# Covariance attention over 16 images: loops written out, and PE's order of blocks and projections changed

**Profiler page.** How to read it: one execution, slowest core, us unless ns; L and a number is a source line. 1 busy time by engine, 2 the same in 40 slices (tenths; PEclk the granted TensorE clock), 3 DMA queues, 4 the chain that set the end, 5 groups by cost and what they waited for, 6 DMA issues and landing times.

```text
span 1290.9 us, 18487 instructions
## 1 busy us (share of the span) xinstructions
PE 1026.8 (80%) x7392; PEld 343.9 (27%) x7392; DVE 573.5 (44%) x603; ACT 343.8 (27%) x458; POOL 454.0 (35%) x383
## 2 busy tenths in 40 slices
PE   5897978859798797788869769797786788869775
PEld 1323222212322223132222212222232222222211
DVE  1254545516455253453525425354352453626433
ACT  1232323213222232222313213232231222313233
POOL 0152534404344152342414315253241442415347
PEclk9899999979989798899999989999898899989988
DMA  9999999999999999999999999999999999999979
GB/s 391 422 399 426 425 426 426 425 425 426 425 426 427 427 422 426 407 424 426 425 427 423 426 402 415 426 426 425 420 425 426 385 420 426 426 427 417 427 300 380
DMA packets 73997, 538.22 MB, mean 417 GB/s; under 512 B 8224, under 2 KB 8384, under 8 KB 8384
## 3 DMA queue, kind: packets, MB, share of 16 engines
q1 hardware_dynamic: 39168, 285.23, 53.0%
q0 software_dynamic: 34560, 251.67, 46.5%
q10 hardware_dynamic: 192, 0.13, 0.0%
HBM read 268.57 MB, written 268.44 MB: 416 GB/s over the span
## 4 chain that ended last, share of the span: by engine, by line
DMA 46%; PE 31%; DVE 11%; issue 8%; ACT 3%; SPq 0%; POOLq 0%; POOL 0%; DVEq 0%; ACTq 0%
DMA out_dram<-ring 33%; DMA ring<-in_x_dram 13%; PE ps_out L302 13%; DVE ring L445 9%; PE ps_y L277 7%; PE ps_t L260 6%; PE ps_s L267 3%; ACT t_sb L366 2%; PE ps_s L315 1%; DVE tT L436 1%; PE ps_s L309 1%; ACT t_sb L388 1%; SPq L194 0%; ACT t_sb L386 0%; DVE t_sb L465 0%
## 5 line engine op out<-in xcount | busy, mean ns | idle before, releaser
L445 DVE SCALAR_TENSOR_TENSOR ring<-ps_out,weights_sb,ring 128x1024 f32<-128x1024 f32 x376 | 468.6, 1273 | 272.3 <-PE ps_out L302 271.1
L227 POOL TENSOR_TENSOR ring<-ring,shift 128x1024 f32<-128x1024 f32 x120 | 282.2, 2352 | 613.4 <-ACT shift L381 613.4
L302 PE MATMUL ps_out<-y_sb,v_sb 32*128 32x512 f32 x2048 | 351.7, 671 | 129.6 <-DVE ring L445 95.3
L260 PE MATMUL ps_t<-ring,weights_sb 128*32 128x512 f32 x2048 | 260.2, 617 | 75.1 <-DMA ring<-in_x_dram 67.4
L277 PE MATMUL ps_y<-ring,weights_sb 128*32 128x512 f32 x2048 | 286.8, 639 | 0.0
L436 DVE STREAM_TRANSPOSE tT<-t_sb 128x512 f32<-128x512 f32 x128 | 91.2, 713 | 387.9 <-ACT t_sb L366 360.6
L366 ACT ACTIVATE t_sb<-ps_t,weights_sb 128x512 f32<-128x512 f32 x128 | 88.0, 687 | 451.6 <-PE ps_t L260 451.6
L302 PEld LDWEIGHTS ps_out<-y_sb,v_sb 32*128 32x128 f32 x2048 | 102.5, 190 | 376.7 <-DVE ring L445 289.0
L236 POOL DMA_DIRECT2D out_dram<-ring x240 | 132.5, 552 | 186.7 <-DVE ring L445 178.1
L267 PE MATMUL ps_s<-tT 128*128 128x129 f32 x1024 | 156.2, 298 | 28.9 <-DVE tT L436 28.9
L267 PEld LDWEIGHTS ps_s<-tT 128*128 128x128 f32 x1024 | 131.0, 200 | 145.4 <-DVE tT L436 74.7
(11 more groups left out here) (25 smaller groups left out, 50.9 us busy)
## 6 DMA issues: line engine op xcount, KB each, us to landing
ring<-in_x_dram SPq DMA_DIRECT2D x256, 1024.0 KB, 10.6
out_dram<-ring POOLq DMA_DIRECT2D x240, 1024.0 KB, 30.3
out_dram<-ring SPq DMA_DIRECT2D x16, 1024.0 KB, 5.4
weights_sb<-in_weights_dram ACTq DMA_DIRECT2D x1, 98.0 KB, 5.2
w_sb<-in_w_wT_dram ACTq DMA_DIRECT2D x1, 32.0 KB, 5.6
```

The costliest lines, as they stand in the source:

```text
L227: pool.tensor_tensor(block_x, block_x, shift_of(image, n, r), ALU.add).then_inc(shift_added, 1)
L260: mm = pe.matmul(ps_t[q * IC:(q + 1) * IC, :], theta_sb[:, k, :], chunk(image, n, k, q), start=(k == 0), stop=(k == KB - 1))
L302: mm = pe.matmul(ps_out[:, k, c, :], v_sb[rows, bass.ts(k, P)], y_sb[rows, n % 2, :], start=True, stop=True)
L445: dve.scalar_tensor_tensor(out=block_x, in0=ps_out[:, k, :, :], scalar=w_bias[:, k:k + 1], in1=block_x, op0=ALU.add, op1=ALU.add).then_inc ...
```

**Starting point.**

| what | value |
|---|---|
| time, median of 3 | 1293.4 us (1292.98 to 1293.84) |
| the profiled execution's own time | 1292.84 us |
| its span | 1290.9 us |
| PE, DVE, POOL, ACT busy, share of the span | 80%, 44%, 35%, 27% |
| DMA | 538.22 MB, mean 417 GB/s |
| DMA rate in the best and the worst of 40 slices | 427 GB/s, 300 GB/s |
| mean granted TensorE clock | 0.947 of full |

**Task.**

```python
xf = x.reshape(b, c, m)                                   # 16, 256, 16384, float32
g_x = einsum('ic,bcm->bim', g_w, xf) + g_b                # 32 rows
t = einsum('ic,bcm->bim', theta_w, xf) + theta_b          # 32 rows
mu = mean(t, axis=-1)
sigma = (einsum('bim,bjm->bij', t, t) / m - mu[:, :, None] * mu[:, None, :]) / sqrt(32)
attn = softmax(sigma, axis=-1)
y = einsum('bij,bjm->bim', attn, g_x)
out = einsum('ci,bim->bcm', w_w, y) + w_b + xf
```

**Modification.** All loops over images are written out, so every wait has a constant. `MADE` holds, for each block, how many blocks its engine will have made then. PE expands both halves of channel block 0, then projects (both channel blocks of it) and takes the moments, then expands both halves of channel block 1. ps_out now has a pair of banks for each half instead of each channel block. DVE has half 0 of each, and, in images 0 to 14, half 1 of channel block 0. In the last image it has half 1 only in the first unit and in the last one.

```diff
-    ROUNDS = HALVES
-    DVE_BLOCKS, ACT_BLOCKS = 3, 1
-    FREE = 2
+    def by_vector(image, n, k, half):
+        if half == 0:
+            return True
+        if image < LAST_IMAGE:
+            return k == 0
+        return n == 0 and k == 0 or n == LAST and k == 1
+
+    FREE = 1
...
-        ps_out = ctx.enter_context(nc.psum_tensor("ps_out", [P, KB, 2, CHUNK], fp32))
+        ps_out = ctx.enter_context(nc.psum_tensor("ps_out", [P, HALVES, 2, CHUNK], fp32))
...
+            def store_last(n, k):
+                sp.wait_ge(out_added, MADE[LAST_IMAGE, n, k, 0])
+                sp.wait_ge(out_added if by_vector(LAST_IMAGE, n, k, 1) else shift_added, MADE[LAST_IMAGE, n, k, 1])
+                sp.dma_start(out_blocks[LAST_IMAGE, :, k, bass.ts(n, TILE)], ring[:, slot(LAST_IMAGE, n, k)])\
+                    .then_inc(last_stored[n * KB + k], 16)
...
-            def expand(image, n, r):
+            def expand(image, n, k):
...
-                for k in range(KB):
...
+                for half in range(HALVES):
+                    if units(image, n, k) > 0:
+                        before = *unit(units(image, n, k) - 1), half
+                        pe.wait_ge(out_added if by_vector(*before) else wy_copied, MADE[before])
                     for c in range(2):
-                        q = 2 * half_of(k, r) + c
+                        q = 2 * half + c
                         rows = slice(q * IC, (q + 1) * IC)
-                        mm = pe.matmul(ps_out[:, k, c, :], v_sb[rows, bass.ts(k, P)], y_sb[rows, n % 2, :],
+                        mm = pe.matmul(ps_out[:, half, c, :], v_sb[rows, bass.ts(k, P)], y_sb[rows, n % 2, :],
                                        start=True, stop=True)
-                    mm.then_inc(wy_done[k], 1)
+                    mm.then_inc(wy_done[half], 1)
...
             def both_phases(image):
-                later = after(image)
                 for n in range(TILES):
-                    for r in range(ROUNDS):
-                        expand(image, n, r)
-                        if n + 2 < TILES:
-                            project(image, n + 2, r)
+                    expand(image, n, 0)
+                    if n + 2 < TILES:
+                        for k in range(KB):
+                            project(image, n + 2, k)
                     if n > LAG:
-                        moments_of(later, n - LAG - 1)
+                        moments_of(image + 1, n - LAG - 1)
+                    expand(image, n, 1)
                     if n >= LAG:
-                        theta(later, n - LAG)
+                        theta(image + 1, n - LAG)
...
-            with pe.Fori(0, CYCLES) as c:
-                for j in range(CYCLE):
-                    both_phases((c, j))
+            for image in range(LAST_IMAGE):
+                both_phases(image)
             for n in range(TILES):
-                for r in range(ROUNDS):
-                    expand((CYCLES, 0), n, r)
+                for k in range(KB):
+                    expand(LAST_IMAGE, n, k)
                     if n + 2 < TILES:
-                        project((CYCLES, 0), n + 2, r)
+                        project(LAST_IMAGE, n + 2, k)
...
             def add_out(image, n):
                 for k in range(KB):
-                    for r in range(ROUNDS):
-                        if k == 1 and r in act_rounds(image):
-                            continue
...
+                    for half in range(HALVES):
+                        if by_vector(image, n, k, half):
+                            x_of = block_of(image, n, k, half)
+                            dve.wait_ge(wy_done[half], units(image, n, k) + 1)
```

More of the change, by code:

```diff
@@ L30, in covariance_attention_kernel @@
     SLOTS = 24
-    CYCLE = 3
-    LOADS_A_CYCLE = CYCLE * UNITS // SLOTS
-    CYCLES = IMAGES // CYCLE
     LAG = 2
     LAST = TILES - 1
-    assert KB == 2 and HALVES == 2 and CYCLES * CYCLE == IMAGES - 1 and CYCLE * UNITS % SLOTS == 0
-    ROUNDS = HALVES
-    DVE_BLOCKS, ACT_BLOCKS = 3, 1
-    FREE = 2
[L48 to L55, removed]
@@ L57, in count @@
-    def count(image, an_image, n):
-        return image[0] * (CYCLE * an_image) + (image[1] * an_image + n)
-    def tiles(image, n):
[L61 to L88, removed]
+    LAST_IMAGE = IMAGES - 1
+    assert KB == 2 and HALVES == 2
+    def by_vector(image, n, k, half):
[4 more added lines that the diff above has]
+        return n == 0 and k == 0 or n == LAST and k == 1
@@ new lines, in covariance_attention_kernel @@
+    FREE = 1
+    MADE = {}
+    dve_made = act_made = FREE
+    for image in range(IMAGES):
+        for n in range(TILES):
+            for k in range(KB):
+                for half in range(HALVES):
+                    if by_vector(image, n, k, half):
+                        dve_made += 1
+                    else:
+                        act_made += 1
+                    MADE[image, n, k, half] = dve_made if by_vector(image, n, k, half) else act_made
+    def tiles(image, n):
+        return image * TILES + n
@@ L90, in slot, with units @@
+    def units(image, n, k):
+        return tiles(image, n) * KB + k
     def slot(image, n, k):
-        return (image[1] * UNITS + n * KB + k) % SLOTS
+        return units(image, n, k) % SLOTS
     def marks(image, n, k):
-        return image[0] * (16 * LOADS_A_CYCLE) + 16 * ((image[1] * UNITS + n * KB + k) // SLOTS + 1)
+        return 16 * (units(image, n, k) // SLOTS + 1)
     def unit(u):
-        i, rest = divmod(u, UNITS)
-        return (i // CYCLE, i % CYCLE), rest // KB, rest % KB
+        return u // UNITS, u % UNITS // KB, u % KB
@@ L173, in covariance_attention_kernel @@
         y_ready = sem("y_ready")
-        wy_done = [sem(f"wy_done{k}") for k in range(KB)]
+        wy_done = [sem(f"wy_done{half}") for half in range(HALVES)]
         out_added = sem("out_added")
@@ L182, in spare, with shift_of, block_of @@
             return (IMAGES * UNITS + n) % SLOTS
-        def shift_of(image, n, r):
-            return ring[:, spare(n), bass.ts(r, PAIR)] if is_last(image) else shift[:]
+        def shift_of(image, n, k):
+            return ring[:, spare(n), bass.ts(k, PAIR)] if image == LAST_IMAGE else shift[:]
+        def block_of(image, n, k, half):
+            return ring[:, slot(image, n, k), bass.ts(half, PAIR)]
         block = ctx.enter_context(nc.Block())
@@ L193, in load @@
                 s = slot(image, n, k)
-                sp.dma_start(ring[:, s], x_blocks[number(image), :, k, bass.ts(n, TILE)]).then_inc(x_loaded[s], 16)
+                sp.dma_start(ring[:, s], x_blocks[image, :, k, bass.ts(n, TILE)]).then_inc(x_loaded[s], 16)
+            def store_last(n, k):
[3 more added lines that the diff above has]
+                    .then_inc(last_stored[n * KB + k], 16)
             for u in range(SLOTS):
@@ L205, in _ @@
                 for k in range(KB):
[L206 to L209, removed]
+                    store_last(n, k)
             for s in range(SLOTS):
-                sp.wait_ge(stored[s], 16 * (((IMAGES - 1) * UNITS - 1 - s) // SLOTS + 1))
+                sp.wait_ge(stored[s], 16 * ((LAST_IMAGE * UNITS - 1 - s) // SLOTS + 1))
             for u in range(UNITS):
@@ L216, in _, with add_shift, store @@
         def _(pool):
+            def add_shift(image, n, k):
+                made = MADE[image, n, k, 1]
+                x_of = block_of(image, n, k, 1)
+                pool.wait_ge(wy_copied, made)
+                pool.tensor_tensor(x_of, x_of, shift_of(image, n, k), ALU.add).then_inc(shift_added, 1)
+            def store(image, n, k):
+                s = slot(image, n, k)
+                pool.wait_ge(out_added, MADE[image, n, k, 0])
+                pool.wait_ge(out_added if by_vector(image, n, k, 1) else shift_added, MADE[image, n, k, 1])
+                pool.dma_start(out_blocks[image, :, k, bass.ts(n, TILE)], ring[:, s]).then_inc(stored[s], 16)
             pool.memset(ident[:], 0.0).then_inc(zeroed, 1)
@@ L222, in _ @@
             pool.memset(shift[:], 0.0).then_inc(shift_added, FREE)
[L224 to L239, removed]
+            for image in range(IMAGES):
                 for n in range(TILES):
-                    add_shift(image, n, 0)
                     for k in range(KB):
-                        store(image, n, k)
-            for n in range(TILES):
-                for r in range(ROUNDS):
-                    add_shift(LAST_IMAGE, n, r)
+                        if not by_vector(image, n, k, 1):
+                            add_shift(image, n, k)
+                        if image < LAST_IMAGE:
+                            store(image, n, k)
         @block.tensor
@@ L253, in theta @@
             def theta(image, n):
-                if not (n == 0 and is_first(image)):
+                if tiles(image, n) > 0:
                     pe.wait_ge(t_copied, tiles(image, n))
@@ L271, in project @@
             def project(image, n, k):
```

(104 more changed lines are left out.)

13 lines of the change are left out of this document (7 added, 6 removed).

**After the run.** The edit hardly moved the run time (-0.19%).

The changed kernel takes 1290.26 us (median of 22 runs, 1288.57 to 1296.43) against 1292.69 us of the kernel before in the same comparison (22 runs, 1291.26 to 1298.22). The ratio is 0.9981, 95% interval 0.9972 to 0.9990: 2.4 us faster, where 9.0 us were forecast. The profiled execution took 1289.75 us, with a span of 1288.0 us. Images are counted from 0 to 15.

The account below looks back on a forecast made before the run. The prediction took the DMA, busy nearly throughout with a full rate of about 426 GB/s, as the bound. 1293.4 - 5.5 (loops) - 1.0 (order) - 2.5 (end) = 1284.4 us; range 1279.0 to 1290.5 us, 8 times in 10.

Parts of the forecast that it names:

- Four stalls of PE, 23.6 us, cost about 5.5 us through the dips behind them: At the loop's four returns: PE idles 23.6 us, mostly hidden behind queued transfers; writing loops out wins an estimated 5.5 us.
- The mechanism of the stalls: Before PE's first expansion: four waits without a profiled cause stand where the loop goes back; written-out code has no return.
- The new order flattens the dip at 70 us, 1 us: After each attention: both halves of the first channel block precede a projection, so stores go earlier; about 1 us less.
- The last image's first store earlier and the last addition on DVE, 2.5 us: Last image: second addition begins about 2.3 us earlier, last block's second half goes to DVE; 2.5 us counted.
- The strongest way to the other side, more fetch stalls and a starved tail, 1298 us: Straight code stalls engines on fetches more often, ACT and POOL starve the tail: about 1298 us; slower had chance 0.04.
- The two terms of the order and the end together: Block order after each attention, 1.0 us, and the last image's end, 2.5 us, were to be gained.
- Direction: Whole kernel: faster by over 0.2% with chance 0.88, within 0.2% 0.08, slower 0.04.

**Why the prediction was wrong.**

The main cause of the outcome: between the first stores of images 1 and 14 the pace of this kernel is set by one of the 16 DMA engines that is late, and the change does not touch it. Each transfer lands in sixteen parts, one for each engine, and counts as landed with the last. By the last parts of its stores an image takes 80.09 us in the kernel before and 80.07 us in the kernel after, with and without the stalls. With all computation left out, loads and stores alone keep their engines in step and take 78.54 us an image and 1263.98 us in all. Adding to them some 14,300 PE instructions on a constant tile, which no transfer waits for, made one engine 15.8 us late and the whole 1278.84 us long. So the lateness comes with the instructions that run beside the transfers, and both kernels run nearly the same ones (7392 matmuls in each); how these hold one engine up is not shown. What the change gained, it gained mostly outside these images: of the 3.0 us between the two profiled executions 2.3 us lie in image 0, 0.3 us in the 13 images and 0.4 us at the end.

- **"Four stalls of PE, 23.6 us, cost about 5.5 us through the dips behind them": wrong, and this is the step that failed.** The stalls went (7.8 us of such idle time left, none over 0.5 us), but with the loops alone written out the kernel took 1294.99 us against 1292.97 us, ratio 1.0015 (0.9999 to 1.0030): no gain. With four pauses of PE, 22 us together, put back into the kernel after, the 13 images that hold them took 1040.7 us instead of 1040.9. The error was to take a dip in the rate of 16 engines together as time lost. It is lost only if the engine that ends last has it. Here the ones that were ahead had it: at the three returns with a dip behind them the first part of the next store came 11.9, 12.3 and 14.6 us behind the one before it in place of 4.9, the last part 5.0, 5.6 and 5.1 us behind in place of 5.0. In hindsight the profile of before had the sign: 0.06 of the DMA busy, at 27 GB/s, from 1242 to 1246 us, one engine alone at work.
- **The mechanism of the stalls** was read rightly as tied to the loop's return: they vanish when the loop is written out. The Trainium skill, page "Runtime: NRT & Kernel Launch", section "Instruction fetch mechanics", states that a taken branch whose target is outside the fetched window has to wait for a fetch. The trace agrees: PE stands idle for 5.6 to 6.0 us at each of the four returns, and in each of these idle times a fetch packet of 16 KB begins (at 282.6, 521.5, 761.2 and 1003.0 us). By that page this is a reason to write loops out; here it was worth no time.
- **"The new order flattens the dip at 70 us, 1 us": right in place, too small in size.** The rate in that window rose from 281 to 336 GB/s, and the last part of image 0's fourth store landed at 78.8 us instead of 81.3. The engines are still nearly in step there, so they all gain: 2.3 us stood at image 1's first store in the two profiled executions (142.7 against 145.0). The profile of the kernel after with pauses added, which has the same instructions up to there, shows only 0.5 us (144.4), so this term varies from execution to execution.
- **"The last image's first store earlier and the last addition on DVE, 2.5 us": mis-sized.** The store was issued 4.6 us earlier, at 1242.15 in place of 1246.72 us. But 2.4 us of that lead stood already when the late engine had stored the image before, at 1244.2 us after and 1246.6 us before. And the lead did not last: the second unit's second half now goes through ACT and POOL, whose addition takes 2.4 us, and its store was issued 5.2 us behind the first (2.3 us in the kernel before), so only 1.7 us earlier than before. From the end of the image before to the end of the span it took 44.3 us before and 43.8 us after: 0.5 us in place of 2.5.
- **The strongest way to the other side, more fetch stalls and a starved tail, 1298 us**, did not come about as told: PE's idle time of unknown cause before an expansion was never over 0.5 us. The tail does hand over its second store late, by the 5.2 us above.
- **The two terms of the order and the end together** were 3.5 us. With the loops written out and nothing else the ratio was 1.0015, with the whole change 0.9981, so the rest of the change is worth some 4.4 us (an estimate, 2 to 7 us). The sum of these two was not far off; the 2.3 and 0.5 us above are from one execution of each kernel.
- **Direction** was right, since the ratio's interval (0.9972 to 0.9990) is below 1, but by 0.19%, where 0.88 had been put on more than 0.2%. The gain was 2.4 us where the sum had 9.0, and the largest of its three terms, 5.5 us, was not there at all.

What stays open: why the kernel with only its loops written out came out at 1.0015 and not at 1.000, and with it how much of the gap from 1294.99 to 1290.26 us the new order made, beyond what the two profiled executions show in image 0. Which of the 16 DMA engines is late, and what in the running of instructions holds it up, no run here shows.

**What to carry to other kernels.**

A kernel that is bound by DMA can be bound by its last DMA engine, and not by the mean rate of all, as this one was. Before a dip in GB/s is priced as lost time, look for stretches where the busy share stands at one sixteenth or where the parts of one transfer land far apart; if an engine is late there, a stall of a compute engine can be hidden, as the 5.6 to 6.0 us stalls were behind a lateness of 7 to 18 us here. Run loads and stores alone once, and then with the instructions added: the first gives a floor (1264.0 us here), the second how much of the rest comes with instructions even when no transfer waits for them (14.9 of 26.3 us here).

**What the runs showed of the hardware that was not expected.**

- Instructions cost DMA time even if they touch no data of the transfers: some 14,300 of them, with 56 fetch packets of 16 KB that are 0.3% of the engines' time, lengthened 1263.98 to 1278.84 us. The last part of a store fell back evenly, by 0.06 us a store, with or without a fetch packet near, so the fetches alone are not the cause.
- The Trainium skill, page "DMA: Bandwidth & Descriptors", section "Latency and other measured facts", says that two of the 16 engines are usually slower, and gives as a best guess the descriptor rings of the transfers that GpSimd issues. Here GpSimd issued 240 stores in loads and stores alone too, and no part of a store was more than 2.0 us behind; one engine, not two, stood out, and only once compute instructions ran beside the transfers. The measurement decides against that guess for this kernel.
- The matmuls of the expansion's shape (32 rows, 128 x 512), 2048 of them in both, kept PE busy for 360.3 us in the kernel after and for 1390.2 us with loads and stores alone and matmuls of a constant tile beside them, where all took their rows from the same 32 partitions. The granted clock was 0.940 in the one and 0.614 in the other, which by itself makes a factor of 1.5 and not 3.9. The kernel goes through four groups of 32 partitions; no run here varies that alone.
